# A recommender tower on eight cores: when the layer-1 weights are loaded, and in which order the first masked rows are made

## The chip, the cores and the metric

The kernel runs on the 8 cores of one Trainium2 chip. The batch of 512 samples is cut into 64 samples for each core; the cores do not talk to each other. The metric is the device time of the slowest core in microseconds. "Before" is the median of three runs, 159.07 us (156.04, 159.07 and 173.74). The span of a core is the time from its first to its last instruction.

Names of the engines: PE is TensorE, DVE VectorE, ACT ScalarE, POOL GpSimd, SP SyncE. SPq and ACTq are the queues on which SyncE and ScalarE issue DMAs.

## The reference

For each sample, 32 rows of 64 numbers are fetched from 32 tables by index. Two layers of a compressed interaction network work on them, their sums and a dense context go through three dense layers.

```python
def _cin_layer(h, h0, W, b):
    Wr = W.reshape(W.shape[0], Hn, Mn)
    x = jnp.einsum('bhd,bmd,ohm->bod', h, h0, Wr) + b[None, :, None]
    return jax.nn.relu(x)
e = jnp.stack([tbl_0[ids[:, 0]], ..., tbl_31[ids[:, 31]]], axis=1)      # 512 x 32 x 64
x1 = _cin_layer(e, e, W1, b1)                                          # 128 outputs
direct2 = _cin_layer(x1[:, :64], e, W2, b2)
z = jnp.sum(jnp.concatenate([x1[:, 64:], direct2], axis=1), axis=-1)
h = jnp.concatenate([z, dense_ctx], axis=1)
h = jnp.maximum(h @ W_top1 + b_top1, 0.0)
h = jnp.maximum(h @ W_top2 + b_top2, 0.0)
y = h @ W_top3
```

All of it is float32. Layer 1 uses that the products of two rows are symmetric, so both weights of a pair are added (w1a + w1b) before use.

## The kernel before

A core's 64 samples are 8 **units** of 8 samples; a unit is a tile of 128 partitions by 512 columns (8 samples of 64 numbers). The 128 partitions of a gathered tile are 32 fields by 4 sample groups, in two **halves** of 64 columns (`NG` = 2), each fetched by one indirect DMA of GpSimd.

Each engine has its own program written out by hand, and semaphores order the engines against each other. An engine runs its instructions in the order in which they are written, so whatever stands behind a wait waits with it. That holds for SyncE too, which issues nearly all DMAs.

- **GpSimd** gathers units 0 to 6 first. Ahead of unit 2 it waits until both halves of unit 0 have landed, ahead of unit u > 2 until unit u - 2 has. Then it forms remainders of layer 2 (line 275).
- **SyncE** loads the ids, the pick matrix, the layer-1 weights (`w1ab` and `w1x`, lines 354 and 355), then stores the gathered tiles of units 1 and 2 to memory and reads them back in the layouts that the products need: `same` (line 315), `roll` (line 321) and `x_sides` (line 328).
- **ScalarE** rounds the two halves of unit 0 (line 677), then issues the loads of the layer-2 weights (`w2_raw`, `spread_sb`, `w2_whole`, lines 678 to 680).
- **Unit 0** is not stored and read back, since that takes long. Its layouts are picked on TensorE instead: a 0/1 matrix times the gathered rows. To keep float32 accuracy each half is cut into a rounded part and a remainder. VectorE multiplies each of them by a mask (line 476), which gives `rows_part` and `rows_rest`, and TensorE picks from `rows_part` (line 805) and adds the pick from `rows_rest` (line 808). The results are `same_ps`, eight `roll` tiles and the rows of the far products.
- VectorE then adds the layer-1 weights (`w1_sb` at line 497, `w1x_sum` at line 499), forms the products of unit 0 for layer 1 (line 410), the far products (line 421) and, later, the products for layer 2 (line 442). ScalarE rounds, copies and drains.
- TensorE runs layer 1 (lines 767 and, for the far products, 764) and layer 2 (lines 782 to 792) unit after unit, with layer 1 a unit or two ahead.

`s_gather0[n]` counts the landing of half n of unit 0, `s_rows_part` and `s_rows_rest` the masked halves, `s_w1` and `s_w1x` the loads of the layer-1 weights, `s_picked` the picks.

Of the kernel before, what the change touches and what calls it, by code (L numbers as in the profile page):

```python
# [5 lines left out]
ALU = mybir.AluOpType  # L6
ACT = mybir.ActivationFunctionType
AX = mybir.AxisListType
F32 = mybir.dt.float32
# [7 lines left out]
BATCH, F, D = 512, 32, 64  # L17
# [91 lines left out]
def build(nc, ids, table, pick, spread, w1ab, w1x, consts, w2, wt1, wt2, ctxT, out):  # L109
# [3 lines left out]
    def store_dst(unit):  # L113
        return bass.AP(rows.tensor, unit * 2 * F * N, [[NG * D, P], [F * N, 2], [1, NG * D]])
# [11 lines left out]
    with ctx:  # L126
        def sb(name, shape, dt=F32):
            return ctx.enter_context(nc.sbuf_tensor(name, shape, dt))

        def sem(name):  # L130
            return ctx.enter_context(nc.semaphore(name))
# [3 lines left out]
        gathered = sb("gathered", [P, U, NG * D])  # L135
# [41 lines left out]
        row_part, row_rest = rest[:, NP - 2, 0:NG * D], feat2[:, 8, 0:NG * D]  # L177
        rows_part, rows_rest = part[:, NP - 2], part[:, NP - 1]
# [4 lines left out]
        first_roll, far_bank = banks[:, 2:2 + T1], banks[:, 7]  # L183
# [6 lines left out]
        s_gather0 = [sem(f"s_gather0_{n}") for n in range(NG)]  # L190
        s_gather = [sem(f"s_gather{u}") for u in range(U)]
        s_store = [sem(f"s_store{u}") for u in range(U)]
        s_zeros, s_pick, s_pick_ready, s_picked, s_spread = sem("s_zeros"), sem("s_pick"), sem("s_pick_ready"), sem("s_picked"), sem("s_spread")
        s_blank, s_w1x_part = sem("s_blank"), sem("s_w1x_part")
        s_rows_part, s_row_part, s_row_rest, s_rows_rest = sem("s_rows_part"), sem("s_row_part"), sem("s_row_rest"), sem("s_rows_rest")
# [19 lines left out]
        def made1(unit, n):  # L215
            return unit * (T1 // GROUP) + n + 2
# [17 lines left out]
        def far(unit):  # L234
            return (unit if unit < 2 else unit // 2 + 1) + 1
# [65 lines left out]
        @block.sync  # L301
        def _(sp):
            def store(u):
                sp.wait_ge(s_gather[u], 16 * NG)
                sp.dma_start(store_dst(u), gathered[:, u].unsqueeze(1).to_broadcast([P, 2, NG * D])).then_inc(s_store[u], 16)

            def load_same(u):
                if u >= SLOTS:
                    last = u - SLOTS
                    if last == 0:  # L310
                        sp.wait_ge(s_pair1, made1(last, T1 // GROUP - 1))
                        sp.wait_ge(s_far, far(0))
                    else:
                        sp.wait_ge(s_same_ps, last)
                sp.dma_start(same[:, u % SLOTS], same_src(u)).then_inc(s_same[u % SLOTS], 16)

            def load_roll(u, g):
                if u >= ROLL_SLOTS:
                    sp.wait_ge(s_pair2, pair2(u - ROLL_SLOTS, PAIRS2 - GROUPS + g))
                for j in range(g * GROUP, (g + 1) * GROUP):  # L320
                    sp.dma_start(roll[:, u % ROLL_SLOTS, j], roll_src(u, j)).then_inc(s_roll[u % ROLL_SLOTS][g], 16)  # L321

            def load_sides(u):
                if u >= 2:
                    sp.wait_ge(s_far, far(u - 2))
                c = u % 2
                for side in range(2):
                    sp.dma_start(x_sides[c * XK:(c + 1) * XK, side], side_src(u, side)).then_inc(s_sides[c], 16)  # L328

            def load_xa(u):  # L330
                sp.wait_ge(s_x1, u + 1)
                for i in range(A_ARR):
                    if u > SLOTS:
                        sp.wait_ge(s_xa_ps[i], u - SLOTS + 1)
                    src = x1[i:i + (HG - 1) * HSTEP + 1:HSTEP, u % SLOTS].unsqueeze(1).to_broadcast([HG, Q, N])
                    sp.dma_start(xa[:, u % SLOTS, i], src).then_inc(s_xa[u % SLOTS][i], 16)

            def load_layer1(u):
                sp.wait_ge(s_store[u], 16)
                load_same(u)  # L340
                load_roll(u, 0)
                load_roll(u, 1)
                if u % 2 == 0:
                    load_sides(u)
                    sp.wait_ge(s_store[u + 1], 16)
                    load_sides(u + 1)

            def load_layer2(u):
                load_roll(u, 2)
                load_roll(u, 3)  # L350

            sp.dma_start(ids_sb[:], ids).then_inc(s_ids, 16)
            sp.dma_start(pick_raw[:], pick).then_inc(s_pick, 16)
            sp.dma_start(w1ab_sb, w1ab).then_inc(s_w1, 16)
            sp.dma_start(w1x_sb, w1x).then_inc(s_w1x, 16)
            store(1)
            store(2)
            sp.wait_ge(s_store[1], 16)
            load_same(1)
            load_roll(1, 0)  # L360
            store(3)
            load_roll(1, 1)
            load_sides(1)
            load_layer1(2)
            load_layer2(1)
            store(4)
            store(5)
            for u in range(3, U):
                load_layer1(u)
                load_layer2(u - 1)  # L370
                load_xa(u - 1)
                if u == 3:
                    store(6)
                    store(7)
            load_layer2(U - 1)
            for dst, src in ((wt1_sb, wt1), (wt2_sb, wt2)):
                sp.dma_start(dst[:], src).then_inc(s_head, 16)
            load_xa(U - 1)
            sp.wait_ge(s_z1, U - SUMS_DVE)
            sp.wait_ge(s_z1_dve, SUMS_DVE)  # L380
            sp.dma_start(z1[0:(CTX - 1) * HSTEP + 1:HSTEP], ctxT).then_inc(s_ctx, 16)
            sp.wait_ge(s_y, 1)
            sp.dma_start(out.rearrange("b o -> o b"), y_sb[:]).then_inc(s_out, 16)
            sp.wait_ge(s_out, 16)

        @block.vector
        def _(dve):
# [85 lines left out]
            def mask_rows(dst, src, n):  # L473
                cols = slice(n * D, (n + 1) * D)
                mask = mask_sb.unsqueeze(2).to_broadcast([P, Q, D])
                return nc.vector.tensor_tensor(dst.rearrange("p (q n) -> p q n", q=Q)[:, :, cols],
                                               src[:, cols].unsqueeze(1).to_broadcast([P, Q, D]), mask, ALU.mult)

            nc.vector.memset(zeros[:], 0.0).then_inc(s_zeros, 1)  # L479
            dve.wait_ge(s_zeros, 1)  # L480
            nc.vector.tensor_copy(split_x[XK:].rearrange("p (s n) -> p s n", s=2), zeros[XK:].unsqueeze(1).to_broadcast([XK, 2, 2 * P])).then_inc(s_blank, 1)
# [2 lines left out]
            dve.wait_ge(s_pick, 16)  # L484
            nc.vector.tensor_copy(pick_sb, pick_raw[:]).then_inc(s_pick_ready, 1)
            dve.wait_ge(s_consts, 16)
            for n in range(NG):
                cols = slice(n * D, (n + 1) * D)
                dve.wait_ge(s_gather0[n], 16)
                mask_rows(rows_part, gathered[:, 0], n).then_inc(s_rows_part, 1)  # L490
                dve.wait_ge(s_row_part, n + 1)
                nc.vector.tensor_tensor(row_rest[:, cols], gathered[:, 0, cols], row_part[:, cols].bitcast(F32),
                                        ALU.subtract).then_inc(s_row_rest, 1)
                dve.wait_ge(s_row_rest, n + 1)
                mask_rows(rows_rest, row_rest, n).then_inc(s_rows_rest, 1)
            dve.wait_ge(s_w1, 16)
# [75 lines left out]
            last = U - 1  # L572
# [180 lines left out]
        def _(pe):  # L753
# [50 lines left out]
            def pick_part(dst, first):  # L804
                return nc.tensor.matmul(dst, pick_sb[:, first:first + P], rows_part, start=True, stop=False)

            def pick_rest(dst, first):
                return nc.tensor.matmul(dst, pick_sb[:, first:first + P], rows_rest, start=False, stop=True)

            def shifted(j):  # L810
                return PICK_SHIFTED + Q * Q * j
# [3 lines left out]
            pick_part(same_ps, 0)  # L815
            pick_part(first_roll[:, 0], shifted(0))
            pick_part(first_roll[:, 1], shifted(1))
            pe.wait_ge(s_rows_rest, NG)
            pick_rest(same_ps, 0).then_inc(s_picked, 1)
            pick_rest(first_roll[:, 0], shifted(0))  # L820
            pick_rest(first_roll[:, 1], shifted(1)).then_inc(s_picked, 1)
            for j in (2, 3):
                pick_part(first_roll[:, j], shifted(j))
                last = pick_rest(first_roll[:, j], shifted(j))
            last.then_inc(s_picked, 1)
            pick_part(far_bank, XK)
            pick_rest(far_bank, XK).then_inc(s_picked, 1)
            pe.wait_ge(s_w1_ready, 1)
# [5 lines left out]
            for j in (4, 5):  # L834
                pick_part(first_roll[:, j - 4], shifted(j))
                last = pick_rest(first_roll[:, j - 4], shifted(j))
# [7 lines left out]
            for k, j in enumerate((6, 7)):  # L844
                pick_part(last_roll[:, k], shifted(j))
                last = pick_rest(last_roll[:, k], shifted(j))
# [40 lines left out]
            for n in range(N2 // P):  # L887
                for k in range(N1 // P):
                    if n == 0:
                        pe.wait_ge(s_t1_act if k % 2 else s_t1_dve, k // 2 + 1)  # L890
                    last = nc.tensor.matmul(top2_ps[:, n], wt2_sb[:, k, n * P:(n + 1) * P], t1[:, k],  # L891
                                            start=k == 0, stop=k == N1 // P - 1)
                last.then_inc(s_top2, 1)
            for k in range(N2 // P):
                pe.wait_ge(s_t2_act if k % 2 else s_t2_dve, 1)
                last = nc.tensor.matmul(y_ps, wt3_sb[:, k:k + 1], t2[:, k], start=k == 0, stop=k == N2 // P - 1)
# [69 lines left out]
```

## Time and profile before

| | value |
|---|---|
| median of three runs | 159.07 us (156.04 to 173.74) |
| profiled execution | 155.81 us |
| its span on the slowest core, core 5 | 154.0 us |
| spans of the eight cores | 151.0 to 154.0 us |
| busy: PE, DVE, ACT, POOL | 146.4, 124.2, 111.5, 123.8 us |
| DMA moved | 26.08 MB, mean 169 GB/s |

The profiled execution's 155.81 us contain the span of core 5 and 1.8 us around it. Busy time is that of instructions on the engine. The profile counts time from the start of the span, and a row of the timeline shows start, duration, engine, line, operation, tiles, and in brackets how long the engine idled before it and what ended that.

### The profile page before, as it was taken

What the parts mean: (1) busy time and instruction counts of PE and PEld (TensorE: products, weight loads), DVE (VectorE), ACT (ScalarE), POOL (GpSimd) and SP (SyncE); (2) the same over time, 40 slices, a digit from 0 to 9 for tenths busy, and PEclk for the clock granted to TensorE, in tenths of its full rate; (3) what the DMA queues carried; (4) which work ended last, traced back from release to release, by engine and by line L of the source; (5) the groups of instructions that cost most, each with busy time, mean ns of one, the idle gap of its engine ahead of it and who ended that gap; (6) DMA issues with size and microseconds to landing.
All of it is one profiled execution on the core that took longest, in us unless ns stands there. A gap on an engine that the chain in (4) does not pass through costs nothing.

```text
span 154.0 us, 2114 instructions; the slowest of 8 cores (151.0 to 154.0 us)
## 1 busy us (share of the span) xinstructions
PE 146.4 (95%) x512; PEld 95.1 (62%) x512; DVE 124.2 (81%) x136; ACT 111.5 (72%) x322; POOL 123.8 (80%) x102
## 2 busy tenths in 40 slices
PE   6969999789999999999999999999999999999974
PEld 5844545346456655765487548854886488686773
DVE  2088799699999298569999999799979964999550
ACT  3037754454695998599999888989997989798010
POOL 2754464998997799768999999999999999998000
PEclk9999999999999999999999999999999999999985
DMA  4649399999994899999237995775389230000000
GB/s 23 197 77 277 77 235 250 299 214 332 210 263 153 239 200 259 346 268 300 85 134 197 242 262 190 179 215 221 122 193 248 120 136 1 3 0 4 0 0 0
DMA packets 15822, 26.08 MB, mean 169 GB/s; under 512 B 2242, under 2 KB 4418, under 8 KB 15810
## 3 DMA queue, kind: packets, MB, share of 16 engines
q1 hardware_dynamic: 14722, 24.23, 56.2%
q10 hardware_dynamic: 576, 1.19, 2.9%
q0 software_dynamic: 512, 0.53, 2.3%
q8 instruction: 4, 0.07, 0.2%
q14 instruction: 8, 0.07, 0.1%
HBM read 21.87 MB, written 0.92 MB: 148 GB/s over the span
## 4 chain that ended last, share of the span: by engine, by line
PE 71%; DMA 14%; SPq 4%; POOL 4%; issue 3%; DVE 2%; ACT 1%; DVEq 0%; POOLq 0%
PE banks L792 14%; PE banks L788 14%; PE banks L767 13%; PE banks L789 13%; PE banks L782 12%; DMA gathered<-in_table,idx 7%; DMA roll<-rows 6%; POOL rest L275 2%; SPq L321 2%; PE banks L891 2%; POOL gathered L265 1%; DMA ids_sb<-in_ids 1%; PE banks L764 1%; PE banks L798 1%; SPq L328 1%
## 5 line engine op out<-in xcount | busy, mean ns | idle before, releaser
L275 POOL TENSOR_TENSOR rest<-feat,part 128x512 fp32r<-128x512 f32 x80 | 106.8, 1372 | 4.8 <-ACT part L605 2.4
L442 DVE TENSOR_TENSOR feat<-banks,roll 128x1024 f32<-128x1024 f32 x64 | 75.2, 1214 | 8.4 <-ACT banks L625 7.4
L605 ACT ACTIVATE part<-feat 128x1024 fp32r<-128x1024 f32 (+1 forms) x62 | 55.5, 913 | 9.5 <-DVE feat L442 5.2
L788 PE MATMUL banks<-part,w_part 128*128 128x512 f32 x100 | 46.0, 460 | 0.3 <-ACT part L605 0.3
L792 PE MATMUL banks<-rest,w_part 128*128 128x512 f32 x100 | 39.9, 430 | 0.2 <-DVE rest L450 0.2
L789 PE MATMUL banks<-part,w_rest 128*128 128x512 f32 x100 | 39.6, 396 | 0.0
L646 ACT ACTIVATE banks<-banks,consts_sb 128x64 f32<-128x64 f32 x104 | 30.3, 303 | 0.0
L767 PE MATMUL banks<-feat,w_sb 128*128 128x512 f32 x64 | 29.1, 595 | 0.9 <-DVE feat L410 0.9
L782 PE MATMUL banks<-feat,w_whole 128*128 128x512 f32 x50 | 25.5, 592 | 0.0
L788 PEld LDWEIGHTS banks<-part,w_part 128*128 128x128 f32 x100 | 18.8, 188 | 9.2 <-issue 3.1
L265 POOL DMA_INDIRECT gathered<-in_table,idx x16 | 15.6, 976 | 10.7 <-DMA gathered<-in_table,idx 7.3
L792 PEld LDWEIGHTS banks<-rest,w_part 128*128 128x128 f32 x100 | 18.7, 188 | 8.8 <-issue 2.6
L646 ACT ACTIVATION_READ_ACCUMULATOR banks<-banks,consts_sb 128x1 f32 x104 | 23.3, 224 | 0.0
L789 PEld LDWEIGHTS banks<-part,w_rest 128*128 128x128 f32 x100 | 18.8, 188 | 7.2 <-issue 3.6
L767 PEld LDWEIGHTS banks<-feat,w_sb 128*128 128x128 f32 x64 | 11.9, 189 | 14.0 <-issue 10.8
L410 DVE TENSOR_TENSOR feat<-banks,roll 128x1024 f32<-128x1024 f32 x14 | 17.0, 1216 | 1.2 <-issue 0.7
L450 DVE TENSOR_TENSOR rest<-feat,part 128x512 fp32r<-128x512 f32 x20 | 16.7, 846 | 0.0
L782 PEld LDWEIGHTS banks<-feat,w_whole 128*128 128x128 f32 x50 | 9.5, 189 | 6.1 <-issue 4.5
L641 ACT ACTIVATE x<-banks,consts_sb 128x512 f32<-128x512 f32 x8 | 5.5, 692 | 4.7 <-PE banks L764 4.7
L802 PE MATMUL banks<-zeros 128*128 128x256 f32 x20 | 6.9, 522 | 1.2 <-DVE zeros L479 1.2
L625 ACT ACTIVATE banks<-xa 128x512 f32<-128x512 f32 x12 | 7.8, 653 | 0.0
L802 PEld LDWEIGHTS banks<-zeros 128*128 128x128 f32 x20 | 5.4, 275 | 2.3 <-DVE zeros L479 1.2
(63 smaller groups left out, 77.9 us busy)
## 6 DMA issues: line engine op xcount, KB each, us to landing
roll<-rows SPq DMA_DIRECT2D x56, 256.0 KB, 6.1
xa<-x SPq DMA_DIRECT2D x12, 256.0 KB, 2.5
same<-rows SPq DMA_DIRECT2D x7, 256.0 KB, 4.8
x_sides<-rows SPq DMA_DIRECT2D x14, 128.0 KB, 6.0
wt_sb<-in_wt SPq DMA_DIRECT2D x2, 512.0 KB, 7.6
rows<-gathered SPq DMA_DIRECT2D x7, 128.0 KB, 5.8
feat<-in_w ACTq DMA_DIRECT2D x1, 704.0 KB, 6.5
feat<-in_w1ab SPq DMA_DIRECT2D x1, 512.0 KB, 5.5
```

The costliest lines, as they stand in the source:

```text
L265: pool.indirect_dma_start(gathered[:, u, n * D:(n + 1) * D], None, table, bass.IndirectOffsetOnAxis(ap=idx[:, u * NG + n:u * NG + n + 1], ...
L275: nc.gpsimd.tensor_tensor(rest[:, k], feat2[:, q], part[:, k].bitcast(F32), ALU.subtract).then_inc(s_rest_pool, 1)
L410: nc.vector.tensor_tensor(feat1[:, tiles], x.unsqueeze(1).to_broadcast([P, tiles.stop - tiles.start, N]), shifted, ALU.mult).then_inc(s_pa ...
L442: nc.vector.tensor_tensor(feat2[:, tiles], xa_ps[:, i].unsqueeze(1).to_broadcast([P, GROUP, N]), roll[:, u % ROLL_SLOTS, g * GROUP:(g + 1) ...
L450: nc.vector.tensor_tensor(rest[:, k], feat2[:, q], part[:, k].bitcast(F32), ALU.subtract).then_inc(s_rest_dve, 1)
L605: nc.scalar.activation(part[:, first:last + 1], feat2[:, tiles[0]:tiles[-1] + 1], ACT.Copy).then_inc(s_part, len(tiles))
L646: last = nc.scalar.activation(dst[:, cols], src[:, cols], ACT.Relu, bias=bias, accum_out=z[:, u * UB + b:u * UB + b + 1])
L767: nc.tensor.matmul(ps, w1_sb[:, tile], feat1[:, tile], start=start, stop=stop).then_inc(s_mult1, 1)
L782: nc.tensor.matmul(ps, whole_weights(u, q), feat2[:, q], start=start, stop=stop).then_inc(s_mult2, 1)
L788: nc.tensor.matmul(ps, w2_part[:, w], part[:, k], start=start, stop=False)
L789: nc.tensor.matmul(ps, w2_rest[:, w], part[:, k], start=False, stop=stop).then_inc(s_mult2, 1)
L792: nc.tensor.matmul(ps, w2_part[:, w], rest[:, k], start=start, stop=stop).then_inc(s_mult2, 1)
```

## The change

SyncE waits for the first half of unit 0 before it issues the loads of the layer-1 weights. VectorE makes the masked rounded rows of both halves first, with each half's remainder right behind, and the two masked remainders after that. TensorE picks tile 2 from the rounded rows ahead of its wait for the remainders.

```diff
@@ SyncE
             sp.dma_start(pick_raw[:], pick).then_inc(s_pick, 16)
+            sp.wait_ge(s_gather0[0], 16)
             sp.dma_start(w1ab_sb, w1ab).then_inc(s_w1, 16)
             sp.dma_start(w1x_sb, w1x).then_inc(s_w1x, 16)
@@ VectorE
+            def split_row(n):
+                cols = slice(n * D, (n + 1) * D)
+                dve.wait_ge(s_row_part, n + 1)
+                nc.vector.tensor_tensor(row_rest[:, cols], gathered[:, 0, cols], row_part[:, cols].bitcast(F32),
+                                        ALU.subtract).then_inc(s_row_rest, 1)
...
+            dve.wait_ge(s_gather0[0], 16)
+            mask_rows(rows_part, gathered[:, 0], 0).then_inc(s_rows_part, 1)
+            split_row(0)
+            dve.wait_ge(s_gather0[1], 16)
+            mask_rows(rows_part, gathered[:, 0], 1).then_inc(s_rows_part, 1)
+            split_row(1)
             for n in range(NG):
-                cols = slice(n * D, (n + 1) * D)
-                dve.wait_ge(s_gather0[n], 16)
-                mask_rows(rows_part, gathered[:, 0], n).then_inc(s_rows_part, 1)
-                dve.wait_ge(s_row_part, n + 1)
-                nc.vector.tensor_tensor(row_rest[:, cols], gathered[:, 0, cols], row_part[:, cols].bitcast(F32),
-                                        ALU.subtract).then_inc(s_row_rest, 1)
                 dve.wait_ge(s_row_rest, n + 1)
                 mask_rows(rows_rest, row_rest, n).then_inc(s_rows_rest, 1)
@@ TensorE
             pick_part(first_roll[:, 1], shifted(1))
+            pick_part(first_roll[:, 2], shifted(2))
             pe.wait_ge(s_rows_rest, NG)
             pick_rest(same_ps, 0).then_inc(s_picked, 1)
             pick_rest(first_roll[:, 0], shifted(0))
             pick_rest(first_roll[:, 1], shifted(1)).then_inc(s_picked, 1)
-            for j in (2, 3):
-                pick_part(first_roll[:, j], shifted(j))
-                last = pick_rest(first_roll[:, j], shifted(j))
-            last.then_inc(s_picked, 1)
+            pick_rest(first_roll[:, 2], shifted(2))
+            pick_part(first_roll[:, 3], shifted(3))
+            pick_rest(first_roll[:, 3], shifted(3)).then_inc(s_picked, 1)
```

On VectorE, between the cast of the pick matrix and the first products, the program had these rows before; in brackets are the semaphores that a row waits for.

```order
L476 TENSOR_TENSOR part<-gathered,consts_sb 128x4x64 [waits s_gather0_0,s_consts]
L492 TENSOR_TENSOR feat2<-gathered,rest 128x64 [waits s_row_part]
L476 TENSOR_TENSOR part<-feat2,consts_sb 128x4x64 [waits s_row_rest]
L476 TENSOR_TENSOR part<-gathered,consts_sb 128x4x64 [waits s_gather0_1]
L492 TENSOR_TENSOR feat2<-gathered,rest 128x64 [waits s_row_part]
L476 TENSOR_TENSOR part<-feat2,consts_sb 128x4x64 [waits s_row_rest]
L497 TENSOR_TENSOR w1_sb<-feat2 128x512 [waits s_w1]
L499 TENSOR_TENSOR w1x_sum<-feat2 128x128 [waits s_w1x]
L410 TENSOR_TENSOR feat1<-same,banks 128x512 [waits s_picked,s_first_same] x2
```

And these are the rows of VectorE at the same place in the changed kernel, whose line numbers are a few higher:

```order
L477 TENSOR_TENSOR part<-gathered,consts_sb 128x4x64 [waits s_gather0_0,s_consts]
L483 TENSOR_TENSOR feat2<-gathered,rest 128x64 [waits s_row_part]
L477 TENSOR_TENSOR part<-gathered,consts_sb 128x4x64 [waits s_gather0_1]
L483 TENSOR_TENSOR feat2<-gathered,rest 128x64 [waits s_row_part]
L477 TENSOR_TENSOR part<-feat2,consts_sb 128x4x64 [waits s_row_rest] x2
L504 TENSOR_TENSOR w1_sb<-feat2 128x512 [waits s_w1]
L506 TENSOR_TENSOR w1x_sum<-feat2 128x128 [waits s_w1x]
L411 TENSOR_TENSOR feat1<-same,banks 128x512 [waits s_picked,s_first_same] x2
```

The first masked remainder moved behind the second half; the two sums of the layer-1 weights stand where they stood, ahead of the products.

On SyncE, the start of the queue before (`feat` holds the raw weights for a while, `rows` is the memory that units are stored to):

```order
L352 DMA ids_sb<-in_ids 128x17
L353 DMA pick_raw<-in_pick 128x368
L354 DMA feat<-in_w1ab 128x1024
L355 DMA feat<-in_w1x 128x256
L305 DMA rows<-gathered 128x2x128 [waits s_gather1]
```

The same rows of SyncE in the changed kernel:

```order
L352 DMA ids_sb<-in_ids 128x17
L353 DMA pick_raw<-in_pick 128x368
L355 DMA feat<-in_w1ab 128x1024 [waits s_gather0_0]
L356 DMA feat<-in_w1x 128x256
L305 DMA rows<-gathered 128x2x128 [waits s_gather1]
```

The order of the queue is the same; its third load now has a wait.

## Rows read from the trace of the kernel before

**Rows 1.** The page: its first line, and busy time of the engines.

```profile
span 154.0 us, 2114 instructions; the slowest of 8 cores (151.0 to 154.0 us)
PE 146.4 (95%) x512; PEld 95.1 (62%) x512; DVE 124.2 (81%) x136; ACT 111.5 (72%) x322; POOL 123.8 (80%) x102
```

**Rows 2.** The chain that ended last, core 5: start, us, what.

```profile
10.48 6.41 DMA gathered<-in_table,idx
...
32.36 0.47 PE banks L764
```

**Rows 3.** Timeline of core 5: DMAs issued by SyncE, GpSimd and ScalarE.

```profile
1.68 0.42 SPq L354 DMA_DIRECT2D feat<-in_w1ab  x1
2.15 0.43 SPq L355 DMA_DIRECT2D feat<-in_w1x  x1
...
3.33 1.09 POOL L265 DMA_INDIRECT gathered<-in_table,idx  x1 [0.28 <-POOL idx L279]
4.70 0.94 POOL L265 DMA_INDIRECT gathered<-in_table,idx  x1 [0.27 <-issue]
...
8.54 0.34 ACTq L678 DMA_DIRECT2D feat<-in_w  x1
...
9.28 0.94 POOL L265 DMA_INDIRECT gathered<-in_table,idx  x1 [1.21 <-DMA gathered<-in_table,idx]
...
9.39 0.45 ACTq L680 DMA_DIRECT2D w_whole<-in_w  x1
```

**Rows 4.** Issue to landing, core 5: gathers one to three, then loads; KB, us.

```profile
gathered<-in_table,idx POOLq DMA_INDIRECT x1, 4.4
...
gathered<-in_table,idx POOLq DMA_INDIRECT x1, 3.8
...
gathered<-in_table,idx POOLq DMA_INDIRECT x1, 3.0
...
feat<-in_w1ab SPq DMA_DIRECT2D x1, 512.0 KB, 5.5
feat<-in_w1x SPq DMA_DIRECT2D x1, 128.0 KB, 5.4
...
w_whole<-in_w ACTq DMA_DIRECT2D x1, 320.0 KB, 6.8
```

**Rows 5.** Timeline of core 5: a mask, first picks, weight sums, products, far products.

```profile
8.41 0.43 DVE L476 TENSOR_TENSOR part<-feat,consts_sb 128x256 fp32r<-128x256 f32 x1
...
9.32 0.93 PE L805 MATMUL banks<-part,rest 128*128 128x512 f32 x3 [1.24 <-DVE part L476]
...
9.68 0.68 DVE L497 TENSOR_TENSOR w_sb<-feat 128x512 f32<-128x512 f32 x1
...
10.29 0.28 DVE L499 TENSOR_TENSOR w1x_sum<-feat 128x128 f32<-128x128 f32 x1
...
11.15 2.42 DVE L410 TENSOR_TENSOR feat<-same,banks 128x512 f32<-128x512 f32 x3 [0.58 <-ACT same L682]
...
28.83 0.60 ACT L614 ACTIVATE banks<-x_sides 64x512 f32<-64x512 f32 x1 [3.43 <-DMA x_sides<-rows]
...
29.46 0.71 DVE L421 TENSOR_TENSOR banks<-banks,x_sides 64x512 f32<-64x512 f32 x1 [0.75 <-ACT banks L614]
```

**Rows 6.** Timeline of core 4: first products, far products of unit 1, L764.

```profile
11.01 2.42 DVE L410 TENSOR_TENSOR feat<-same,banks 128x512 f32<-128x512 f32 x3 [0.58 <-ACT same L682]
...
28.01 0.71 DVE L421 TENSOR_TENSOR banks<-banks,x_sides 64x512 f32<-64x512 f32 x1
...
30.91 0.47 PE L764 MATMUL banks<-split_x,w1x_split 128*128 128x512 f32 x1
```

**Rows 7.** Issue to landing on core 4, the first load of the layer-2 weights.

```profile
feat<-in_w ACTq DMA_DIRECT2D x1, 704.0 KB, 4.7
```

**Rows 8.** Stretches of core 5: length, busy by engine, granted clock, DMA share, GB/s.

```profile
7.00:9.00 2.00, 1.08 (x6) 0.60 (x4) 1.15 (x4) 0.51 (x2) 0.94 (x1) 1.00 0.25 26
...
10.50:16.50 6.00, 5.71 (x18) 3.07 (x18) 4.63 (x8) 4.72 (x7) 2.81 (x3) 1.00 0.85 240
```

**Rows 9.** The tail of core 5, same columns.

```profile
150.00:154.00 4.00, 2.08 (x11) 1.39 (x10) 0.23 (x2) 0.31 (x1) 0.00 (x0) 0.50 0.00 0
```

## The prediction

> **What bounds the kernel now.** I read the page first: 154.0 us of span and TensorE busy for 95% of it [rows 1]. So the steady part is bound by TensorE, and a change to the first 12 us can count only by the time at which TensorE enters that part. The mark I use for this is the last layer-1 matmul of unit 1 (L764), the last long wait of TensorE at the start: on core 5, the slowest, it begins at 32.36 [rows 2], and 154.0 - 32.36 = 121.6 us follow. What has to be read, then, is what sets L764 of unit 1.
>
> Two chains meet there. The **VectorE chain** starts with the first products of unit 0 (L410), which I call P. On core 4 P is 11.01, the far products of unit 1 (L421) begin at 28.01 and L764 at 30.91: 17.00 and then 2.90 us [rows 6]. On core 5 P is 11.15, L421 comes at 29.46 and L764 again 2.90 us later [rows 2, 5]. The step from P to L421 is there 18.31 us, which is 1.31 more than on core 4. The row of the ScalarE copy that feeds L421 says why: on core 5 it waited 3.43 us for x_sides and began at 28.83 [rows 5]. So core 5 is held by the **gather chain**: the gathers of unit 2 land at 10.48 + 6.41 = 16.89 [rows 2], SyncE's second store waits for them, and every re-read of the rows, x_sides among them, is queued behind that store. VectorE has 1.31 us of slack on core 5 and none on core 4.
>
> **The change part by part.**
>
> *The wait ahead of the w1 loads.* Before, SyncE issued w1ab at 1.68 and w1x at 2.15 [rows 3]; they landed 5.5 and 5.4 us later [rows 4], at 7.2 and 7.6, and VectorE, busy with masks, added them only at 9.68 and 10.29 [rows 5]: about 2.1 us were spare. Now both are issued when the first gather of unit 0 has landed. That was 3.33 + 4.4 = 7.7, beside the w1 transfers; the third gather, with most of those transfers over, took 3.0 [rows 3, 4]. Without them I take 3.33 + 3.0 = 6.4 with a little for SyncE's wake-up, so 6.5 for the issue of w1ab and 7.0 for w1x. The latest is 7.7, as before.
>
> How long w1ab then takes is not in the trace, since it now travels next to the layer-2 weights, which ScalarE issues right after the second gather. The nearest row is its own, 5.5 us. A larger load, 704 KB, landed in 4.7 on core 4 [rows 7]; a smaller one, w_whole, took 6.8 on core 5 behind two others of its queue [rows 4]. These are the ends. I take 5.5: w1ab at 12.0, w1x at 7.0 + 5.4 = 12.4.
>
> VectorE's order has not been eased: the w1 sum and the w1x sum still stand ahead of the products. So P = 12.0 + 0.61 (from the start of the first sum to the start of the second, 9.68 to 10.29) + 0.28 (the second) = 12.9, against 11.15 [rows 5]; w1x, there at 12.4, is not the later one. **P moves by 1.75 us.** Behind the waiting sums stand the products, behind these ScalarE's rounding and copies of unit 0 and TensorE's layer 1. With the 19.90 us of core 4 L764 comes at 32.8 on core 5: 1.75 less 1.31 of slack, **+0.44 us**. Cores without slack move by the whole 1.75, but from 30.9 to about 32.7, beside core 5 and not behind it.
>
> With the ends: at 4.7 us P is 6.5 + 4.7 + 0.89 = 12.1, inside the slack, and costs nothing; at 7.7 + 6.8 + 0.89 = 15.4 it costs 4.25 - 1.31 = +2.9.
>
> A rule of the Trainium skill speaks against this edit: DMA: Bandwidth & Descriptors, "Rules for kernel authors", advises to issue a DMA early and to wait on it late so that its fixed cost overlaps. Before, the rows show just that, and by the rule alone all of the 1.75 us would be lost; the sum above says 0.44, since 1.31 of them lie beside the gather chain.
>
> *The gather chain.* With the second gather of unit 0 at 4.70 + 3.0 = 7.7 instead of 4.70 + 3.8 = 8.5, GpSimd's gathers of unit 2 need no longer wait the 1.21 us that they now wait, and start some 0.9 us before 9.28 [rows 3, 4]. Against that the 640 KB of w1 now move in the same stretch as the layer-2 weights: at the 240 GB/s of 10.5 to 16.5 [rows 8] they need 2.7 us of the DMA engines, of which 0.8 to 1.3 (the lead of the w1 issue over the layer-2 issue) pass before the others begin. The gathers of unit 2 so land between 0.9 earlier and 2.7 - 0.8 = 1.9 later; I take 0.4 later, near the middle, which is no more than what the VectorE chain gives. The two chains end in a maximum, so this adds nothing to +0.44.
>
> *The order of the masks.* Each half's masked rounded rows now come before the masked remainders, so the remainder of half 0 (0.43, [rows 5]) stands behind the second gather instead of ahead of it. TensorE's wait for both remainders ends at most 0.43 later. Price zero, since VectorE would then wait for w1ab until 12.0, and the masks are over by 9.1 to 10.2. If w1 landed early, the 0.43 would be P's.
>
> *The picks.* Tile 2's first pick moves ahead of the wait for the remainders; that is one matmul of about 0.3 (0.93 for three, [rows 5]), and the picks of tiles 0 and 1 may end that much later. ScalarE's copy of the first tile, which ended just ahead of P, is now early by comparison with w1. Price zero, for the same cover.
>
> **The sum.** L764 +0.44, then 121.6 us that change in nothing: 155.81 + 0.44 = 156.3 us, on the profiled execution's own time, whose span was 154.0. That time lies near the lowest of the three runs, 156.04; their median is 159.07 and the highest 173.74, with no change at all between them. My number is against the profiled execution and stands 2.8 below that median.
>
> **The rivals.**
>
> *w1 starves (the slower side).* Three streams share the DMA engines: w1 from SyncE, the layer-2 weights from ScalarE, gathers from GpSimd. If w1 ends only with the layer-2 weights (the last of them was issued at 9.39 and landed at 16.2 before, [rows 3, 4]), then P = 16.2 + 0.89 = 17.1 and L764 is late by 5.95 - 1.31 = 4.6: 160.4. It decides over 2% (3.1 us, about what a measurement of this kernel can tell from no change) from P = 15.6, w1ab landing at 14.7. For it: layer-2 loads took 6.8 beside each other. Against: w1 is issued about 1.3 us ahead of them.
>
> *The gather chain decides.* The gathers of unit 2 land 1.9 later: L764 moves by 1.9, 157.7. For it: the stretch 10.5 to 16.5 is the one in which they already took 6.41. Against: they are issued 0.9 earlier.
>
> *The gathers gain and w1 is in time.* By the DMA page's fit in "Anatomy of one DMA" (made for loads of GpSimd: 2.0 us + bytes / 436e3) 512 KB would take an estimated 3.2 us; the 5.5 of the trace disagrees, and decides. As a mechanism of this kernel: if w1ab lands by 10.5, P stays near 11.15 and L764 goes with the gather chain, 0.9 earlier: 154.9. Against it stand all loads of this size in the rows.
>
> *The clock.* TensorE's pause between the picks and layer 1 of unit 0 grows by P's 1.75 us. The pause ahead of the picks, 1.24 us, left the granted clock at 1.00 [rows 5, 8]; in the thin tail it is 0.50, the lower of the two levels [rows 9]. If the longer pause brings the lower level, three matmuls in series on the way from P to L764 of unit 0 take twice their 0.47 [rows 2], about +1.4: 157.7. The Trainium skill (TensorE: Matmul & The Clock Gate, "HAM oscillation") says that idle gaps of TensorE can bring the low clock back; the tail rows agree.
>
> **How the numbers follow.** Forecast, +0 to +1.5 us: 0.62. Gain: 0.13. Gather chain: 0.08. Clock: 0.07. Starved w1: 0.10. The likeliest gives 156.3. Low end 154.9, the gain case; the starved case beyond the high bound of the known costs (155.81 + 2.9 = 158.7) is left out, but the runs of before reach 159.07 in the middle of three with nothing changed, so the high end is 159.3. Faster by over 2% needs 3.1 us, which not even the gain case holds: 0.03. Slower by over 2%: the starved case, 0.10. Within: 0.87.
>
> **What would show it.** In the changed profile: w1ab issued at 6.4 to 7.7 and the first w1 sum at 12 or so, with VectorE waiting for that DMA; P at 12.9; L764 of unit 1 at 32.5 to 33 on all cores, closer together than now; about 121.6 us after it. The step from P to L421 should be near 17.0 on the slowest core too, where it is 18.31 now. I am wrong if w1ab lands before 11 or after 14, if x_sides still holds L421, or if the 121.6 us change.

## The result and the profile after

The changed kernel is slower. Over ten executions each, the ratio of its time to that of the kernel before is **1.0188, 95% interval 1.0126 to 1.0249**; its lowest time is 157.77 us against 155.50. Its median is 173.02, outside my range, but that number says little of the change: in most of the ten runs (and in some of the kernel before) two or more cores ran at a granted clock near 0.82, and such runs are left out of every ratio here; an experiment has none where too few others were left, of it or of the kernel before beside it. The ratio by itself stands for 1.9% of 155.8 = 2.9 us, where I had forecast 0.5. The profiled execution took 157.15 us, against 155.81.

The page after, its first line and the engines' busy time, answers to [rows 1]:

```profile
span 155.3 us, 2114 instructions; the slowest of 8 cores (151.3 to 155.3 us)
PE 146.0 (94%) x512; PEld 94.2 (61%) x512; DVE 124.2 (80%) x136; ACT 111.4 (72%) x322; POOL 124.3 (80%) x102
```

The work is the same; the span is 1.3 us longer. The timeline of core 5 after answers to [rows 3] and [rows 5] (start, duration, engine and line, then the wait just before and its releaser):

```profile
6.04 0.94 POOL L265 DMA_INDIRECT gathered<-in_table,idx  x1 [0.27 <-issue]
...
6.10 0.33 SPq L355 DMA_DIRECT2D feat<-in_w1ab  x1
...
7.61 0.33 ACTq L685 DMA_DIRECT2D feat<-in_w  x1
...
9.92 0.94 POOL L265 DMA_INDIRECT gathered<-in_table,idx  x1 [0.27 <-issue]
...
11.04 0.69 DVE L504 TENSOR_TENSOR w_sb<-feat 128x512 f32<-128x512 f32 x1 [2.20 <-DMA feat<-in_w1ab]
...
11.85 2.41 DVE L411 TENSOR_TENSOR feat<-same,banks 128x512 f32<-128x512 f32 x3
...
15.11 2.35 SPq L305 DMA_DIRECT2D rows<-gathered  x2
...
15.35 0.94 POOL L265 DMA_INDIRECT gathered<-in_table,idx  x1 [4.49 <-DMA gathered<-in_table,idx]
...
20.66 0.36 SPq L305 DMA_DIRECT2D rows<-gathered  x1
...
22.27 1.23 SPq L328 DMA_DIRECT2D x_sides<-rows  x2
...
29.71 0.60 ACT L621 ACTIVATE banks<-x_sides 64x512 f32<-64x512 f32 x1 [3.28 <-DMA x_sides<-rows]
...
30.34 0.71 DVE L422 TENSOR_TENSOR banks<-banks,x_sides 64x512 f32<-64x512 f32 x1 [0.69 <-ACT banks L621]
...
33.23 0.47 PE L771 MATMUL banks<-split_x,w1x_split 128*128 128x512 f32 x1 [0.69 <-DVE split_x L390]
```

And these are SyncE's rows of the same core before, for the same stores and x_sides:

```profile
10.84 6.43 SPq L305 DMA_DIRECT2D rows<-gathered  x2
...
19.24 0.58 SPq L305 DMA_DIRECT2D rows<-gathered  x1
...
21.06 1.21 SPq L328 DMA_DIRECT2D x_sides<-rows  x2
```

Read the VectorE rows first. VectorE does wait for w1ab now, 2.20 us, but P is only 11.85 on this core, against 11.15; over the eight cores its mean is 11.05 against 11.10. Then SyncE's: the first store, which waits for unit 1's gathers, moved from 10.84 to 15.11. The first re-read, right behind the second store, comes hardly later on this core (17.32 before, 17.51 now), but the third store does (19.24 and 20.66), and with it x_sides and the copy for L422, which still waits for x_sides. From P to L422 it is 18.49 us, not 17.00: the gather chain holds the core, as before, only later.

The issue-to-landing view of core 5 says what the loads took: the two rows of w1, the first load of the layer-2 weights and the last of them (KB, us; before: [rows 4]).

```profile
feat<-in_w1ab SPq DMA_DIRECT2D x1, 512.0 KB, 4.9
feat<-in_w1x SPq DMA_DIRECT2D x1, 128.0 KB, 4.8
...
feat<-in_w ACTq DMA_DIRECT2D x1, 704.0 KB, 7.9
...
w_whole<-in_w ACTq DMA_DIRECT2D x1, 320.0 KB, 8.2
```

w1 is quicker than the 5.5 before; the layer-2 loads, 6.5 and 6.8 before on this core, pay. The stretch from 7.00 to 9.00 on core 5, with 0.25 and 26 GB/s before [rows 8], is now full (length, busy by engine, granted clock, DMA share, GB/s):

```profile
7.00:9.00 2.00, 1.52 (x8) 0.99 (x7) 1.23 (x4) 0.26 (x1) 1.48 (x2) 1.00 0.72 186
```

It is the stretch in which unit 1's gathers are in flight. The chain that ended last (core 1 after) tells the rest; it answers to [rows 2], where the long piece was one gather of unit 2, 10.48 + 6.41:

```profile
7.07 7.24 DMA gathered<-in_table,idx
14.32 0.26 issue
14.57 0.94 POOL gathered L265
...
15.79 4.30 DMA gathered<-in_table,idx
20.09 0.02 issue
20.11 0.36 SPq L305
...
24.30 8.15 DMA roll<-rows
32.45 0.14 issue
32.58 0.47 PE banks L771
```

The second gather of unit 1 takes 7.24; GpSimd waits for it before it may issue unit 3's, these take 4.30, and the third store, which waits for unit 3, stands in SyncE's queue ahead of x_sides until they have landed. The chain's last step names a re-read of `roll`, but by the program L771 waits only for `split_x`, as its row on core 5 above shows; on core 1 `split_x` and that re-read end within 0.02 us of each other. Where nothing holds the third store, it follows the first re-read by 1.9 us.

One profile of each kernel is not enough here, since they scatter. The table has means over the eight cores, from three profiles of before, three of the changed kernel, and those of the experiments. "Re-read" is the issue of the first re-read, right behind the second store; the last column is the last layer-1 matmul of unit 1 on the slowest core of each profile.

| kernel | P | first store | re-read | third store | x_sides issued | L421/422 | L764/771 | slowest |
|---|---|---|---|---|---|---|---|---|
| before (3 profiles) | 10.90 | 11.13 | 15.87 | 18.28 | 20.06 | 28.30 | 31.20 | 32.37, 32.66, 32.43 |
| changed (3) | 11.04 | 14.08 | 16.89 | 19.45 | 21.21 | 29.02 | 31.93 | 33.40, 33.74, 33.12 |
| wait only | 11.01 | 13.84 | 16.79 | 19.27 | 21.03 | 28.61 | 31.50 | 32.82 |
| order only | 10.87 | 10.50 | 15.88 | 17.82 | 19.66 | 28.53 | 31.43 | 34.55 (one stalled core; 30.98 the mean of the others) |
| extra load | 10.98 | 12.83 | 17.69 | 20.16 | 21.92 | 29.39 | 32.28 | 34.58 |
| changed, w_whole late (2) | 10.98 | 13.59 | 16.26 | 19.71 | 21.39 | 28.63 | 31.53 | 33.50, 32.91 |

From before to changed: P +0.14, first store +2.95, re-read +1.02, x_sides +1.15, L764 +0.73 in the mean and +0.93 on the core where it comes last. What follows it is nearly unchanged on the profiled pair in the mean of the cores, 120.92 and 121.05 us. On the cores with the longest span it is not: L764 came at 32.36 on core 5 before and at 32.58 on core 1 after, and 121.6 and 122.7 us followed.

### The profile page after: what moved, and what is told of

The parts are those of the page before. It is cut to its first block, busy times and chain, and to the rows that moved or that the text cites. A ratio compares the mean times of both kernels' runs of the same rounds, so it can differ in the third digit from the quotient of the medians.

```text
span 155.3 us, 2114 instructions; the slowest of 8 cores (151.3 to 155.3 us)
## 1 busy us (share of the span) xinstructions
PE 146.0 (94%) x512; PEld 94.2 (61%) x512; DVE 124.2 (80%) x136; ACT 111.4 (72%) x322; POOL 124.3 (80%) x102
## 4 chain that ended last, share of the span: by engine, by line
PE 69%; DMA 14%; ACT 4%; issue 4%; POOL 3%; SPq 2%; DVE 2%; DVEq 0%; ACTq 0%
PE banks L795 13%; PE banks L799 13%; PE banks L774 13%; PE banks L796 13%; PE banks L789 11%; DMA gathered<-in_table,idx 7%; DMA roll<-rows 5%; POOL gathered L265 3%; ACT banks L653 2%; ACT part L612 2%; PE banks L898 2%; DMA ids_sb<-in_ids 1%; PE banks L771 1%; SPq L321 1%; PE banks L805 1%
## 5 line engine op out<-in xcount | busy, mean ns | idle before, releaser
L612 ACT ACTIVATE part<-feat 128x1024 fp32r<-128x1024 f32 (+1 forms) x62 | 55.5, 912 | 10.2 <-DVE feat L443 4.7
L621 ACT ACTIVATE banks<-x_sides 128x512 f32<-128x512 f32 (+1 forms) x4 | 2.4, 598 | 7.9 <-DMA x_sides<-rows 7.9
L809 PE MATMUL banks<-zeros 128*128 128x256 f32 x20 | 6.2, 479 | 1.2 <-DVE zeros L486 1.2
```

What stands on the lines that cost most here:

```text
L612: nc.scalar.activation(part[:, first:last + 1], feat2[:, tiles[0]:tiles[-1] + 1], ACT.Copy).then_inc(s_part, len(tiles))
```

## The experiments

**Which of the two edits.** The kernel before with the wait alone, and the changed kernel without it, against the changed kernel again:

```diff
+ sp.wait_ge(s_gather0[0], 16)        # wait only: added to the kernel before
- sp.wait_ge(s_gather0[0], 16)        # order only: removed from the changed kernel
```

> The changed kernel unchanged, for a second profile and more times beside the parts. Theory A (the layer-1 weights now share the DMA engines with the gathers of units 1 and 2, which land later, and with them x_sides and the last layer-1 matmul of unit 1): ratio about 1.015 to 1.02; the second store-to-memory wait on gathers late as in the first profile (first store at 13 to 15 us where it was 9.4 to 11.2), that matmul at 30.8 to 33.4 (mean 32.1, before 31.5). Theory B (the new order of masks and picks costs): the same ratio, but the first products later than before. Theory C (nothing at the start counts; the difference lies behind that matmul, in the tail and its clock): the time after that matmul well above the 120 to 121.6 us of before.

> Before plus only the wait ahead of the layer-1 loads. Theory A: all of the loss, ratio 1.015 to 1.02, first store at 13 to 15 us. Theory B: no loss, 0.997 to 1.003. Theory C: anything within 1 per cent, with the matmul's time not deciding.

> Only the new order of masks and picks, layer-1 weights loaded at once as before. Theory A: 0.998 to 1.002, first store at 9.4 to 11.2 us, first products at 10.9 to 11.5. Theory B: 1.015 to 1.02.

Measured on one chip, against the same runs of before: changed again **1.0128** (1.0052 to 1.0205), wait only **1.0109** (1.0058 to 1.0159), order only **1.0003** (0.9962 to 1.0044); two, five and four runs of them count. The cost is the wait's, though below the 1.015 to 1.02 that I expected of it; the order is worth nothing within 0.4%, as priced. One row each of SyncE's first two stores shows the late store with the wait only (core 0) and the early one with the order only (core 1); they are among the latest and the earliest, and the means are in the table, 13.84 and 10.50.

```profile
14.97 2.36 SPq L305 DMA_DIRECT2D rows<-gathered  x2
```

```profile
9.42 6.97 SPq L305 DMA_DIRECT2D rows<-gathered  x2
```

**Is it VectorE's wait or the transfers?** The kernel before keeps its early w1, so VectorE waits for nothing new, and loads 640 KB a second time into slots not yet in use (a tile of its own has no room in SBUF), behind the same wait as in the changed kernel. SyncE waits for that copy only ahead of the slots' first load for unit 2:

```diff
+ sp.wait_ge(s_gather0[0], 16)
+ sp.dma_start(xa[:, 0]..., w1ab)
+ sp.dma_start(xa[:, 1, 0, 0:2*P]..., w1x)
```

> Before, the layer-1 weights loaded at once, and the same 640 KB loaded a second time, into tiles that are free until unit 2, behind the wait for the first gather; no engine waits for that copy before unit 2. Theory A (640 KB more among the gathers of units 1 and 2 and the layer-2 weights make those gathers, and with them x_sides, land later): ratio 1.01 to 1.03 as for the wait alone (1.011) or more; first store at 12.5 to 15 us against 9.4 to 11.2; first products of unit 0 as before at about 11.1. Theory D (what costs is that the layer-1 sums wait for their weights): 0.997 to 1.003.

P stayed at 10.98, and the ratio is **1.0057** (1.0011 to 1.0102): slower with no wait of VectorE, though by less than the 1.01 to 1.03 expected. Core 7, the slowest of it:

```profile
7.93 0.33 SPq L360 DMA_DIRECT2D xa<-in_w1ab  x1
...
10.28 8.62 SPq L306 DMA_DIRECT2D rows<-gathered  x2
...
19.87 0.62 SPq L316 DMA_DIRECT2D same<-rows  x1
```

Bytes at that time are enough to hold the gathers: on this core those of unit 2, since this load started later (7.93, not 6.1); in the mean the first store moved too, by 1.70 us. The size is not the changed kernel's own (0.6% against 1.3 to 1.9%), although L764 is even later here (32.28 in the mean): the mark and the ratios do not go in step from one kernel to the next.

**Taking bytes out of the same stretch.** In the changed kernel, ScalarE issues the last layer-2 load (320 KB) at about 14.6 instead of 8.5:

```diff
  act.dma_start(spread...)
- act.dma_start(w2_whole...)
  ...
  round_far(0)
+ act.dma_start(w2_whole...)
```

> The changed kernel, but ScalarE issues the 320 KB of w2_whole only after the rounding of the far products of unit 0 (about 15 us instead of 8). Theory A: half of the added bytes are taken out of the stretch in which the gathers of units 1 and 2 travel, so half of the loss or more comes back: 1.000 to 1.006 to before. Theory D: the loss stays, 1.010 to 1.015. If w2_whole is then late for layer 2 of unit 0 (it lands at 19.5 to 21, wanted at 19.8), up to 1 us is lost again.

> The changed kernel with w2_whole late, again: 1.000 to 1.006 to before, and 0.5 to 1.5 per cent below the changed kernel.

**1.0036** (1.0002 to 1.0069) and, repeated, **1.0026** (0.9991 to 1.0061), against 1.0128 and 1.0188 of the changed kernel on other chips. How much of the loss is gone is less sure than these ratios look: beside the repeat only one run of the changed kernel counts, and its 155.89 us is 0.6 above the late load's mean of 155.27 and 1.0 above the 154.89 of before. The table says how far the chain moved: the re-read comes 0.63 earlier than in the changed kernel, but the third store is no earlier. The late load now travels beside unit 3's gathers, for which that store waits; core 1 shows the meeting.

```profile
13.34 0.94 POOL L265 DMA_INDIRECT gathered<-in_table,idx  x1 [2.85 <-DMA gathered<-in_table,idx]
13.59 0.33 ACTq L696 DMA_DIRECT2D w_whole<-in_w  x1
14.55 0.95 POOL L265 DMA_INDIRECT gathered<-in_table,idx  x1 [0.27 <-issue]
...
19.99 0.37 SPq L305 DMA_DIRECT2D rows<-gathered  x1
```

The same move with w1 at once (order and late w_whole) would have been the version to beat both:

> The same late w2_whole with the new order of masks and picks, layer-1 weights at once. Theory A: as the kernel with the old order and late w2_whole, within 0.3 per cent, since the order alone gave 1.0003.

> New order of masks and picks, layer-1 weights at once, w2_whole late. Theory A: the gather chain gains about 1 us over before, 0.990 to 0.998, the last layer-1 matmul of unit 1 at 30.5 to 32.

The first has no ratio, as every run of the kernel before beside it took 171.5 us or more; its L764 is the earliest of all, 30.84 in the mean and 31.91 on the slowest core. The second gave **1.0064** (1.0033 to 1.0094) where I expected 0.990 to 0.998, with L764 at 33.61 on a core that stalled (last section). Its re-read is early, 14.83 in the mean against 15.87 before, so the gather chain did gain its 1 us; but in nine of the ten runs behind the ratio the slowest core was 1 or 3, the cores on which it stalled in the profile (7 of 19 in the kernel before). It does not beat the kernel before. The late load in the kernel before itself was run too:

> Before with the 320 KB of w2_whole issued after the rounding of the far products of unit 0 (about 15 us instead of 9.4). Theory A (bytes that travel with the gathers of units 1 and 2 hold the gather chain): those gathers land about 1 us earlier than before and the cores held by them gain: 0.990 to 0.998. If w2_whole comes too late for layer 2 of unit 0: 1.000 to 1.006.

It has no ratio, for the same reason; 155.32 us was its lowest time, and two of its cores stalled. Its re-read came at 14.42 in the mean, 1.45 earlier than before: taking bytes out of that stretch moves the gather chain forward.

**Does GpSimd's wait for unit 1 carry the delay?** The changed kernel with gathers issued one unit further ahead, so that unit 3's go out before unit 1's have landed (unit 2's no longer wait for unit 0's either, but went out at 8.5 to 8.6 in the mean, as in the changed kernel):

```diff
- GATHERS_AHEAD = 7, 2
+ GATHERS_AHEAD = 7, 3
```

> The changed kernel with GpSimd allowed to gather three units ahead instead of two, so that the gathers of unit 3 no longer wait for those of unit 1 to land. Theory A1 (the late gathers of unit 1 cost by holding back the gathers of unit 3, the third store and what is queued behind it): most of the loss comes back, 0.998 to 1.005 to before. Theory A2 (they cost by the late first store and the crowded DMA engines): the loss stays, 1.010 to 1.019.

> The changed kernel with three units gathered ahead, again, beside the changed kernel. Theory A1 (loss by way of GpSimd's wait for unit 1 and the third store): 0.998 to 1.005 to before, a good 1 per cent below the changed kernel. Theory A2 (loss by the late first store, the late layer-2 weights and crowded DMA engines): 1.010 to 1.020, as the changed kernel or above it, since still more is in flight at once.

> The changed kernel beside the others on this chip: 1.011 to 1.019.

No ratios; the second was profiled at 162.14 us beside 155.89 for the changed kernel. That is the changed kernel's only run here that counts, 0.6% above the mean of before where I expected 1.1 to 1.9%. Both profiles have stalled cores (last section), which spoils the times but not the start of the others. The re-read is at 17.07 in the mean of the two, as late as in the changed kernel; the third store no longer waits on any core, and x_sides is issued at 20.85, 0.36 earlier. Cores without a stall have L771 at 31.8 and 31.7 in the mean, against 31.93, and at most 32.67 and 32.55, against 33.1 to 33.7. So GpSimd's wait is not the whole cause; it carries a small part of the mean and, it seems, much of what the slowest core loses. The latter was not settled here, as two cores of eight were stalled; the profiles without stalls speak for it ("Is the later L764 scatter?", below).

**Doubling the suspected cost.** The w1 loads wait for unit 1's gathers instead, so that these meet no w1:

```diff
- sp.wait_ge(s_gather0[0], 16)
+ sp.wait_ge(s_gather[1], 16 * NG)
```

> The changed kernel with the layer-1 loads behind the landing of unit 1's gathers instead of unit 0's first half: these gathers no longer share the DMA engines with w1. First store at 9.4 to 11.2 as before; w1ab lands at 14 to 15, first products at 14.5 to 16, far products of unit 1 17.0 us after that and the last layer-1 matmul of unit 1 2.9 later, 34.4 to 36: the VectorE chain decides on every core. Ratio 1.015 to 1.03. If the 19.9 us from first products to that matmul shrink when they start late, 1.00 to 1.01.

163.4 us in the profiled run, and P at 17.4 to 19.2, later than expected. Core 5:

```profile
7.18 0.33 ACTq L685 DMA_DIRECT2D feat<-in_w  x1
...
13.60 0.33 SPq L355 DMA_DIRECT2D feat<-in_w1ab  x1
...
18.39 0.69 DVE L504 TENSOR_TENSOR w_sb<-feat 128x512 f32<-128x512 f32 x1 [9.99 <-DMA feat<-in_w1ab]
...
19.20 2.41 DVE L411 TENSOR_TENSOR feat<-same,banks 128x512 f32<-128x512 f32 x3
```

Here VectorE's wait is the bound, as I had feared for a starved w1. Unit 1's gathers still landed only at 12.0 to 14.0, with no w1 beside them but with the layer-2 weights. The first store was expected at 9.4 to 11.2; that missed. So w1 is one part of the crowd, not all of it. The layer-2 weights are the likely other part: without w1 beside them unit 0's gathers land sooner, and ScalarE, which rounds unit 0 first, issues the layer-2 loads at 7.18 here and at 7.61 in the changed kernel on this core, against 8.54 before [rows 3].

**Loading the 704 KB of layer 2 earlier**, at 4.6, and the same with both moves:

```diff
+ act.wait_ge(s_pick, 16)
+ act.dma_start(w2_raw...)            # behind the warm activation
```

> Before, but ScalarE issues the 704 KB of w2_raw when the pick matrix has landed (about 5 us) instead of after the second gather of unit 0 (8.5). Theory A: the idle DMA time of 7 to 10.5 us is used, gathers of unit 2 land 1 to 2 us earlier, x_sides no longer holds the far products: ratio 0.990 to 0.996. If instead it delays the gathers of unit 0 by as much as it frees later: 1.00 to 1.01.

> The new order of masks and picks with the layer-1 weights loaded at once, w2_raw issued at about 5 us and w2_whole at about 15 us. Theory A: the stretch of the gathers of units 1 and 2 is nearly free of weights, so the gather chain is no longer the later one and the VectorE chain decides on all cores: last layer-1 matmul of unit 1 at 30.3 to 31, ratio 0.988 to 0.995.

Neither has a ratio. In the first, the second half of unit 0 landed at 10.2 to 11.2, and P moved to 12.6 to 14.5: the 704 KB met unit 0's gathers as w1 meets unit 1's in the changed kernel (the granted clock was 0.76 from 10 to 14 us on core 7, so part of P's move can be TensorE's). In the second core 0 had P 12.97, L421 29.97 and L764 32.87, the 17.00 and 2.90 of [rows 6] once more.

**Is the later L764 scatter?** The kernel before, twice again:

> The kernel before, unchanged, for a second profile: how far the last layer-1 matmul of unit 1 on the slowest core scatters with nothing changed. In the three profiles of the changed kernel it came at 33.1 to 33.7, in the one of before at 32.4. If that difference is the change's: 31.8 to 32.7 here, first store at 9.4 to 11.5. If it is scatter: 33 or more.

> A third profile of the kernel before, with the same expectation: 31.8 to 32.7 if the difference is the change's.

154.73 and 155.08 us, slowest L764 32.66 and 32.43. All three profiles of the changed kernel lie above all three of before. The first store, expected at 9.4 to 11.5, missed: it came at 9.7 to 13.6 and at 10.1 to 14.2. Core 4 of the second is the core where L764 came last:

```profile
14.12 1.84 SPq L305 DMA_DIRECT2D rows<-gathered  x2
16.07 0.62 SPq L315 DMA_DIRECT2D same<-rows  x1
...
20.76 0.37 SPq L305 DMA_DIRECT2D rows<-gathered  x1
```

So the kernel before already has cores on which unit 1's gathers land late and the third store waits for unit 3's; the change makes it common. In both of these profiles and in all three of the changed kernel the core with the latest L764 is one whose third store comes 4.0 to 5.6 us after the first re-read. The profile from which I forecast has no such core: 1.9 us on all eight.

## Why the prediction missed, step by step

- **What bounds the kernel**: held. L764 of unit 1 is the mark, the rest is unchanged, and two chains meet there.
- ***The wait ahead of the w1 loads***: failed by size. The first gather landed at 5.8 to 6.1 (I took 6.4) and w1ab was issued at 6.10 on core 5 (6.5). From its issue to the first sum, which can come later than the landing, it took 3.5 to 4.9 us over the cores, 4.2 in the mean, against 5.5 taken from [rows 4]. So P, which was to move by 1.75, moved by 0.14 in the mean of three profiles. I had the row of 4.7 us [rows 7] as the low end; it was the better guess, and still too long.
- ***The gather chain***, "adds nothing": this is the term that failed. I looked at unit 2's gathers alone, where I expected +0.4 and bounds of -0.9 to +1.9; the first re-read came 1.02 later, inside the bounds. What I did not price at all is unit 1's gathers: they are in flight from 6 on, beside the w1 loads, and the first store came 2.95 later. Through GpSimd's wait for them the third store also came later, by 1.17 in the mean. I had priced what unit 0's earlier landing gives GpSimd, but not that it also brings ScalarE's 1.1 MB of layer-2 weights nearer to unit 1's gathers: their issue moved up by 0.5 us in the mean of three profiles (8.09 to 7.56). And with P standing still there was no VectorE delay beside which any of this could hide.
- ***The order of the masks*** and ***the picks***: right, zero within 0.4% (1.0003).
- **The signs I had named**: w1ab landed before 11 on most cores, and x_sides still holds L422. The 121.6 us held in the mean only.
- **The rivals**: *the gather chain decides*, given 0.08 and 157.7 us, is the nearest to what came; but it named unit 2's gathers, and that its 1.9 us lie near the measured loss is luck. *w1 starves* is refuted by P, and was made to happen only by the later wait. *The gathers gain* needed w1ab by 10.5: it was there by about 10 on several cores, but the gathers lost instead. *The clock*: the granted clock stayed at 1.00 on core 5 from 7 to 20 us, but as P hardly moved, the longer pause of this rival did not come either.

The Trainium skill (DMA: Bandwidth & Descriptors, "Rules for kernel authors") advises to issue a DMA early and wait for it late. The ratio of the wait alone, 1.0109, agrees with the advice, though the cost did not come from the reader's wait: P moved by 0.11 there. The same page, "Issuing engines are not separate DMA queues", says that loads of all issuing engines share the 16 DMA engines and interleave. The extra load on SyncE agrees: the first store behind GpSimd's gathers came at 12.83, against 11.13.

**What stays open.** The runs' ratios stand for 1.8 to 2.9 us (1.1% of 161.0, the median of before on the chip of the first three experiments, whose mean granted clock was near 0.92, to 1.9% of 155.8). The profiles show +0.93 at L764 of the slowest core, and +1.3 in the mean of the profiled times (157.15 and 155.89 against 155.81, 154.73 and 155.08). The remaining 0.5 to 1.6 us are not explained. In the profiled pair 1.1 us lie behind the mark on core 1, where TensorE stood idle near 67 us after ScalarE had waited 3.04 us for x_sides of a later unit; three cores of before lost 0.3 to 0.5 us in the same stretch. Stalls like those below may be in the runs without a profile; that was not shown, but in two of the changed kernel's runs that count one core stands alone, 157.5 us beside 155.3 on the next and 157.0 beside 154.1. So part of the 1.9% may be of that kind. That bytes in the gathers' stretch move the gather chain is shown from both sides (added: re-read 1.82 later and the kernel slower; removed: 0.63 to 1.45 earlier); how the loss divides between w1 and the earlier layer-2 loads, and between unit 2's gathers and the third store, was not measured.

## What to carry to other kernels

Delaying a load doesn't only make its reader wait: it moves its bytes into a stretch that others use, so price the transfers in flight there, all of them, gathers of small rows first. Ask also what starts sooner once the load is out of the way: here ScalarE's loads of the layer-2 weights did. Before a load is moved, look at the DMA share of the stretch that it leaves and of the one that it enters; here it went from a stretch with unit 0's gathers to one with unit 1's and 1.1 MB of layer-2 weights. When two chains end in a maximum, a term that "adds nothing" does so only while the other chain really moves.

## What the runs showed of the hardware

In five profiles ScalarE stood still for 1.6 to 7.6 us at the start in waits that the profile puts down to "remote", on core 1 or 3 but for once: order only, the kernel before with the late load, order with the late load (the second), and both of the gathers further ahead. VectorE did so too: for 3.87 us on core 3 of order with the late load, the core of its latest L764, and for 2.80 and 2.47 us on one core in each of the two runs with the 704 KB issued earlier. The profiles of before, of the changed kernel and of the wait alone have none. Core 3 with the gathers further ahead: the last matmul of unit 0's layer 1, then the activation that reads it.

```profile
16.80 0.47 PE L771 MATMUL banks<-split_x,w1x_split 128*128 128x512 f32 x1 [0.41 <-issue]
...
24.80 0.69 ACT L648 ACTIVATE x<-banks,consts_sb 128x512 f32<-128x512 f32 x1 [7.57 <-remote]
```

The matmul was long done when the activation began, and what released it is open. TensorE had nothing to do meanwhile, and its granted clock fell from 1.00, the 2.4 GHz level, to 0.50, the 1.2 GHz one (two stretches: length, busy by engine, granted clock, DMA share, GB/s):

```profile
18.00:20.00 2.00, 0.19 (x1) 0.00 (x0) 0.39 (x1) 0.00 (x0) 1.46 (x3) 1.00 0.56 107
...
22.00:24.00 2.00, 0.00 (x0) 0.00 (x0) 0.00 (x0) 0.00 (x0) 0.11 (x1) 0.50 0.70 198
```

The same came with the later wait, on core 5. The stretch (columns as before), and in the timeline the activation of unit 0's layer 1, 7.78 us after P (19.20):

```profile
16.00:20.00 4.00, 0.00 (x0) 0.00 (x1) 1.61 (x4) 0.31 (x1) 1.88 (x2) 0.50 0.73 233
```

```profile
26.98 0.69 ACT L648 ACTIVATE x<-banks,consts_sb 128x512 f32<-128x512 f32 x1 [2.44 <-PE banks L771]
```

In the changed kernel on core 5 those steps, from 11.85 to 17.25, took 5.40 us. So the clock rival has a real mechanism, which the change's own short wait did not set off.
